# Interleaving VectorE's operations of two blocks, and keeping twenty-one rows of x, in the final part of a mixture-of-experts kernel

### Which function is being tuned?

```python
def reference(...):
    x = hidden_states                                  # 8 x 4096 x 1024, float32
    # mixture of 8 experts, the two best weighted, on the normalised rows
    combine = ...                                      # top-2 of softmax(layernorm(x) @ gate_w)
    h = gelu(einsum('td,edf->tef', layernorm(x), w1) + b1)     # 1024 -> 4096
    y = einsum('tef,efd->ted', h, w2) + b2                     # 4096 -> 1024
    x = x + einsum('ted,te->td', y, combine)
    # dense layer with a 4-bit matrix, and a rank-16 addition
    n = layernorm(x)
    return x + n @ quantize_int4(kernel) + bias + (n @ a) @ b
```

### Which lines change?

VectorE's sum of a block is split in three (first sum, second sum, statistics), and the scaling and the final adds of other blocks are put between them. Twenty-one rows of x are kept rather than fourteen; the seven new ones are put over `stage` (four), `xg` (two) and `kst` (one), and are loaded as soon as these are last used, before the matrix.

```diff
@@ -69,7 +69,7 @@
 C_R, C_EB, C_TRI, C_J, C_IOTA, C_PS, C_W, C_EPS, C_NH, C_S = 0, 64, 128, 192, 208, 248, 250, 282, 283, 284
 NCONST = 286
 NT = 6
-NX = 14
+NX = 21
 B12 = NF + D
 
 
@@ -131,7 +131,7 @@
         xbuf = [put(f"xbuf{i}", 4096, F32, 64 + 16 * i) for i in range(2)]
         lnst = [put(f"lnst{i}", 4 * D, BF16, 96 + 8 * i) for i in range(4)]
         wqT = put("wqT", KD * D, BF16, 0)
-        xt = [put(f"xt{i}", D, F32, 16 + 4 * i) for i in range(NX)]
+        xt = [put(f"xt{i}", D, F32, 16 + 4 * (i - 7))[:, :] for i in range(7, NX)]
         ya = [put(f"ya{i}", D, F32, 72 + 4 * i) for i in range(NT)]
         yb = [put(f"yb{i}", D, F32, 96 + 4 * i) for i in range(NT)]
         tln = [put(f"tln{i}", D, BF16, 120 + 2 * i) for i in range(2)]
@@ -151,6 +151,9 @@
         hot = [stage[:, i * 512:(i + 1) * 512] for i in range(16)]
         kst = sb("kst", [128, D], F32)
         wqp = sb("wqp", [128, D], BF16)
+
+        xt = ([stage[:, 2 * D * i:2 * D * (i + 1)].bitcast(F32) for i in range(4)]
+              + [xg[i][:, :].bitcast(F32) for i in range(2)] + [kst[:, :]] + xt)
         gate_bf = sb("gate_bf", [128, KD * E], BF16)
         a_bf = sb("a_bf", [128, KD * 16], BF16)
         bb_bf = sb("bb_bf", [17, D], BF16)
@@ -435,13 +438,19 @@
                     y.dma_start(wq_d[:, h * D:(h + 1) * D], wqp[:, :]).then_inc(wq_out, 16)
                 if u == NU - 1:
 
+                    for h in range(2):
+                        y.wait_ge(stage_done[h], u)
+                    y.wait_ge(xtr_done, 2 * NU)
+                    y.wait_ge(kst_done, 16)
+                    for i in range(7):
+                        y.dma_start(xt[i], x_d[i * 128:(i + 1) * 128, :]).then_inc(xt_in[i], 16)
                     y.wait_ge(wq_out, 16 * 8)
                     y.wait_ge(p2_done, 32 * u + 4)
                     y.dma_start(wqT[:, :], wq_d).then_inc(wq_in, 16)
-                    for i in range(NX):
-                        if i % 4 == 0:
-                            y.wait_ge(p2_done, 32 * u + 4 * (2 + i // 4))
-                        y.dma_start(xt[i][:, :], x_d[i * 128:(i + 1) * 128, :]).then_inc(xt_in[i], 16)
+                    for i in range(7, NX):
+                        if i % 4 == 3:
+                            y.wait_ge(p2_done, 32 * u + 4 * (1 + i // 4))
+                        y.dma_start(xt[i], x_d[i * 128:(i + 1) * 128, :]).then_inc(xt_in[i], 16)
                 for s in range(2):
                     y.wait_ge(yev_done, 4 * u + 2 * s + 2)
                     y.dma_start(ys_d[u * BT + s * 128:u * BT + (s + 1) * 128, :], ysb[s][:, :]
@@ -450,7 +459,7 @@
                 y.wait_ge(out_done, 2 * (i + 1))
                 y.dma_start(y_d[i * 128:(i + 1) * 128, :], ot[i % 4]).then_inc(y_out[i % 4], 16)
                 if i + NX < NSB:
-                    y.dma_start(xt[i % NX][:, :], x_d[(i + NX) * 128:(i + NX + 1) * 128, :]
+                    y.dma_start(xt[i % NX], x_d[(i + NX) * 128:(i + NX + 1) * 128, :]
                                 ).then_inc(xt_in[i % NX], 16)
             for k in range(4):
                 y.wait_ge(y_out[k], 16 * ((NSB + 3 - k) // 4))
@@ -895,16 +904,21 @@
                     v.engine_nop().then_inc(kst_done, 1)
                     v.engine_nop().then_inc(wqp_done, 1)
 
-            def t_sum(i):
-                k, r, m = i % NX, i % NT, i % 2
+            def t_first(i):
+
+                k, r = i % NX, i % NT
                 v.wait_ge(xt_in[k], 16 * (i // NX + 1))
                 v.wait_ge(ya_in[r], 16 * (i // NT + 1))
-                own.sig(v.scalar_tensor_tensor(xt[k][:, :], ya[r][:, :], wgt[0][:, i:i + 1], xt[k][:, :],
-                                               ALU.mult, ALU.add))
-                own.wait()
+                own.sig(v.scalar_tensor_tensor(xt[k], ya[r][:, :], wgt[0][:, i:i + 1], xt[k], ALU.mult, ALU.add))
+
+            def t_second(i):
+                k, r = i % NX, i % NT
                 v.wait_ge(yb_in[r], 16 * (i // NT + 1))
-                own.sig(v.scalar_tensor_tensor(xt[k][:, :], yb[r][:, :], wgt[1][:, i:i + 1], xt[k][:, :],
-                                               ALU.mult, ALU.add))
+                own.wait()
+                own.sig(v.scalar_tensor_tensor(xt[k], yb[r][:, :], wgt[1][:, i:i + 1], xt[k], ALU.mult, ALU.add))
+
+            def t_stats(i):
+                k, m = i % NX, i % 2
                 own.wait()
                 for h in range(2):
                     own.sig(v.bn_stats(stats[:, m * 48 + h * 6:m * 48 + h * 6 + 6], xt[k][:, h * 512:(h + 1) * 512]))
@@ -958,16 +972,22 @@
             y_rows(NU - 1)
             for p in range(2):
                 v.wait_ge(ys_out[p], 16 * NU)
-            t_sum(0)
+            t_first(0)
+            t_second(0)
+            t_stats(0)
             for i in range(NSB + 2):
-                if i >= 2:
-                    t_out(i - 2, 0)
+                if i + 1 < NSB:
+                    t_first(i + 1)
                 if i < NSB:
                     t_scale(i)
                 if i >= 2:
+                    t_out(i - 2, 0)
+                if i + 1 < NSB:
+                    t_second(i + 1)
+                if i >= 2:
                     t_out(i - 2, 1)
                 if i + 1 < NSB:
-                    t_sum(i + 1)
+                    t_stats(i + 1)
 
 
         def scalar_program(s):
@@ -1053,7 +1073,7 @@
                 s.wait_ge(tnmr_done, i + 1)
                 if i >= 2:
                     s.wait_ge(ttr_done, i - 1)
-                s.activation(tln[i % 2][:, :], xt[i % NX][:, :], AF.Identity, bias=nmr[i % 2][:, 0:1],
+                s.activation(tln[i % 2][:, :], xt[i % NX], AF.Identity, bias=nmr[i % 2][:, 0:1],
                              scale=rstd[i % 2][:, 0:1]).then_inc(tln_done, 1)
                 if i:
                     t_rT(i - 1)
```

More of the change, by code:

```diff
@@ L896, in quantise @@
                     v.engine_nop().then_inc(wqp_done, 1)
-            def t_sum(i):
-                k, r, m = i % NX, i % NT, i % 2
+            def t_first(i):
+                k, r = i % NX, i % NT
                 v.wait_ge(xt_in[k], 16 * (i // NX + 1))
                 v.wait_ge(ya_in[r], 16 * (i // NT + 1))
-                own.sig(v.scalar_tensor_tensor(xt[k][:, :], ya[r][:, :], wgt[0][:, i:i + 1], xt[k][:, :],
-                                               ALU.mult, ALU.add))
+                own.sig(v.scalar_tensor_tensor(xt[k], ya[r][:, :], wgt[0][:, i:i + 1], xt[k], ALU.mult, ALU.add))
+            def t_second(i):
+                k, r = i % NX, i % NT
+                v.wait_ge(yb_in[r], 16 * (i // NT + 1))
                 own.wait()
-                v.wait_ge(yb_in[r], 16 * (i // NT + 1))
-                own.sig(v.scalar_tensor_tensor(xt[k][:, :], yb[r][:, :], wgt[1][:, i:i + 1], xt[k][:, :],
-                                               ALU.mult, ALU.add))
+                own.sig(v.scalar_tensor_tensor(xt[k], yb[r][:, :], wgt[1][:, i:i + 1], xt[k], ALU.mult, ALU.add))
+            def t_stats(i):
+                k, m = i % NX, i % 2
                 own.wait()
```

### Where does the old version spend its time?

The page is one execution under the profiler, slowest core; times in us unless marked ns, Lnnn a source line. Parts: engine busy times, 40 slices in busy tenths (PEclk is TensorE's granted clock), DMA queues, the critical chain, the costliest instruction groups (busy, mean ns, idle before and its releaser), DMA issues.

```text
span 2652.3 us, 44817 instructions; the slowest of 8 cores (2641.3 to 2652.3 us)
## 1 busy us (share of the span) xinstructions
PE 2449.3 (92%) x17369; PEld 1633.3 (62%) x17369; DVE 566.0 (21%) x1079; ACT 695.6 (26%) x1496; POOL 822.2 (31%) x804
## 2 busy tenths in 40 slices
PE   2357999999999999999999999999999999996887
PEld 2334666666666666666666666666666666663333
DVE  4750111111111111111110100111101011103887
ACT  4511222222222222222222222222222222222443
POOL 0012333333333333333333333333333333212331
PEclk9768999999999999999999999999999999998999
DMA  7588149537911693259213941781395111027993
GB/s 228 160 171 159 45 104 181 123 75 139 182 45 53 131 183 78 67 103 212 71 37 69 192 112 46 133 184 40 91 175 108 37 33 53 25 90 235 309 319 136
DMA packets 147025, 327.24 MB, mean 123 GB/s; under 512 B 82035, under 2 KB 82419, under 8 KB 130052
## 3 DMA queue, kind: packets, MB, share of 16 engines
q0 software_dynamic: 112928, 211.79, 40.6%
q1 hardware_dynamic: 33892, 112.59, 12.1%
HBM read 1428.30 MB, written 68.16 MB: 564 GB/s over the span
## 4 chain that ended last, share of the span: by engine, by line
PE 86%; DVE 3%; DMA 3%; another core or an unknown queue 2%; issue 2%; ACT 2%; DVEq 0%; SPq 0%; ACTq 0%; POOL 0%; POOLq 0%
PE P L517 40%; PE Y L534 40%; PE Y L566 3%; DMA ln<-lnst 1%; DMA xbuf<-x 1%; PE T L498 1%; DVE stats L645 1%; PE Y L570 1%; DVE stats L910 1%; DVE xt L906 1%; DVE xt L902 0%; ACT tln L1056 0%; PE Y L488 0%; ACT hT L991 0%
## 5 line engine op out<-in xcount | busy, mean ns | idle before, releaser
L517 PE MATMUL P<-xT,W 128*128 128x256 bf16 x9984 | 1145.4, 273 | 0.9 <-DVE xT L843 0.9
L534 PE MATMUL Y<-W,hT 128*128 128x512 bf16 x4992 | 1128.2, 379 | 0.0
L517 PEld LDWEIGHTS P<-xT,W 128*128 128x128 bf16 x9984 | 975.9, 98 | 164.8 <-issue 1.2
L326 POOL DMA_INDIRECT W<-wcat,idx_w x532 | 552.8, 1039 | 1347.1 <-PE Y L534 720.3
L1028 ACT ACTIVATE hT<-P,b 128x256 bf16<-128x256 f32 x1248 | 523.9, 471 | 1690.9 <-PE P L517 1678.3
L534 PEld LDWEIGHTS Y<-W,hT 128*128 128x128 bf16 x4992 | 488.4, 98 | 522.6
L843 DVE COPY xT<-T 128x1024 bf16<-128x1024 bf16 x78 | 53.9, 691 | 1258.7 <-PE T L498 1257.5
L852 DVE TENSOR_TENSOR ysb<-Y,b 128x512 f32<-128x512 f32 x156 | 100.6, 687 | 460.1 <-PE Y L534 460.1
L862 DVE COPY W<-stage 128x4096 bf16<-128x4096 bf16 x76 | 92.9, 1223 | 236.6 <-PE Y L534 172.6
L566 PE MATMUL Y<-wqT,tlT 128*128 128x512 bf16 x512 | 124.4, 387 | 0.0
L309 POOL DMA_INDIRECT xg<-ln,idx_x x78 | 75.2, 964 | 87.2 <-DMA ln<-lnst 66.4
(11 more groups left out here) (145 smaller groups left out, 659.2 us busy)
## 6 DMA issues: line engine op xcount, KB each, us to landing
ys<-ysb SPq DMA_DIRECT2D x78, 512.0 KB
xbuf<-x SPq DMA_DIRECT2D x32, 512.0 KB, 7.3
W<-wcat POOLq DMA_DIRECT2D x8, 2048.0 KB, 39.2
xt<-x SPq DMA_DIRECT2D x32, 512.0 KB, 9.9
W<-wcat,idx_w POOLq DMA_INDIRECT x532
ln<-lnst SPq DMA_DIRECT2D x8, 1024.0 KB, 9.3
kst<-fk SPq DMA_DIRECT2D x16, 512.0 KB
y<-ysb SPq DMA_DIRECT2D x16, 512.0 KB
```

The costliest lines, as they stand in the source:

```text
L326: g.indirect_dma_start(W[c][:, half * 4096:(half + 1) * 4096], None, wcat_d, bass.IndirectOffsetOnAxis(ap=whalf(u, c, half), axis=0), boun ...
L517: ins = pe.matmul(P[q % 3][:, fl % 2 * BT:(fl % 2 + 1) * BT], W[c][:, k * CF + fl * 128:k * CF + (fl + 1) * 128], xT[u % 2][:, k * BT:(k + ...
L534: ins = pe.matmul(Y[2 * s + m][:, :], hT[n % 3][:, fj * BT + s * 128:fj * BT + (s + 1) * 128], W[c][:, 4096 + fj * D + m * 512:4096 + fj * ...
```

### How long did it take before?

| what | value |
|---|---|
| the profiled execution's own time | 2653.82 us |
| its span, slowest core (core 1) | 2652.3 us |
| spans of the 8 cores | 2641.3 to 2652.3 us |
| granted TensorE clock, mean of the cores | 0.976 to 0.978 |
| DMA in the final part | 61.05 MB, mean 252 GB/s |
| first sum, L902 (VectorE, x32) | 1277 ns each |
| second sum, L906 (x32) | 1285 ns each |
| statistics, L910 (x64) | 685 ns each |
| aggregate, L914 (x32) | 209 ns each |
| shift, L921 (x32) | 159 ns each |
| final add, L929 (x64) | 690 ns each |
| loads of x in the final part | 18, 512 KB each, median 12.6 us to landing |

### What was predicted before the run?

The prediction took VectorE's 5.6 plus 0.2 us a block as the bound: 23 us less over 31 blocks and about 2 at the start make 25, less 5 for DMA, so 20 us gained: 2636 us, range 2626 to 2648.

### What happened to the run time?

New time over old: 0.9907, so faster.

The changed kernel takes 2631.6 us (median of 5 runs) where the kernel before takes 2656.88 us. The ratio is 0.9907, with a 95% interval of 0.9882 to 0.9932, so about 25 us are gained. The ratios, and from here on the medians of the kernels too, are of undisturbed runs alone, without those in which half of the chip showed a lower clock; so taken, the changed kernel has a median of 2630.1 us (5 runs, 2624.7 to 2638.6).

What follows compares the result with a forecast made beforehand.

Steps and rivals of the forecast that it cites:

- the two moves: Last 236 us: an add goes between dependent operations, and the next block's first sum over ScalarE's round trip.
- a loop of final add, sums, normalisation and matmuls: Final part: about 13 us for two blocks, shrinking to some 10.5 us once the sums no longer stand in it.
- VectorE's floor: Final part: VectorE's 5.6 plus 0.2 us a block become the bound after the change.
- 0.75 us a step: Final part: each block takes 0.75 us less, over 31 blocks 23 us.
- DMA can't keep the pace; 5 us off: First 14 blocks of the final part: DMA can't keep a pace of 5.8; gather buffers absorb most, 5 us lost.
- Seven loads fewer, 3.7 MB: Final part: 21 kept rows leave 11 x loads rather than 18; DMA needs about 175 us, under VectorE's 180.
- early loading: Before the final part: the loads of seven rows fall where DMA is idle, and cost nothing.
- 2 us at the start: Start of the final part: block 2's normalisation no longer behind an add that waits for matmuls, about 2 us gained.
- The way to the other side: Final part: stores and x loads crowd out gathers, holding up final adds and matmuls; about 2665 us, slower 0.03.
- 25 less 5: Final part: 25 us gained by steps and start, 5 us taken off for DMA, 20 us gained.

### Why was the prediction right, and where its terms were off?

The prediction said 2636 us, with a range of 2626 to 2648, and faster; measured were 2631.6 us and a ratio of 0.9907 (0.9882 to 0.9932). The direction held, and so did the two moves by which the prediction had the time fall. Two large terms were mis-sized, both too small, and since one is a gain and the other a loss they cancelled in part; that the forecast came out within 5 us of the measured time is to that extent luck.

**Main cause.** The change took out nearly all of the time in which VectorE stood within its own order of operations. Before it, the steps of blocks 5 to 15 (a step runs from one block's first sum to the next one's) took 6.30 and 6.53 us in turn on the slowest core; now they take 5.29 us. Of the 6.30 us, 0.55 were spent at the round trip through ScalarE for the inverse of the standard deviation: VectorE's one-column shift can start only 1.22 us after the aggregate, and one final add did not fill that time. Another 0.45 us were spent between the two sums and the statistics, each of which needs the one before. In every other step VectorE stood another 0.25 us for TensorE's product. The next block's first sum now fills the round trip, and the final adds stand between the dependent operations. The parts hang together: with the shift put back ahead of that sum, and the adds left between the sums, the step was 6.43 us, and the kernel took 2649.1 us, where the kernel before took 2655.8 beside it and the changed one 2630.1. The steps of the 31 blocks add up to 204.6 us before, 199.7 with that exchange and 174.7 as changed (means of the 8 cores).

**That a loop of final add, sums, normalisation and matmuls ran through two blocks, and that taking the sums out of it frees the pace.** There was such a loop, but it held back little. Before the change VectorE stood 5.8 us for products on the slowest core from 2453 to 2640 us, in 15 waits, against 10.8 us for ScalarE's answer in 28. In a pair of steps of 12.83 us the loop accounts for the 0.25 us in which VectorE stood for the product; VectorE's own order alone took 12.6. In the exchange just told the sums are out of the loop, and the step stays at 6.43 us, so a shorter loop was not enough either.

**VectorE's floor, put at 5.6 us of work plus 0.2.** This is the term that was furthest off. Measured: 5.29 us, the wait of 0.17 us included, and TensorE has no gap in such a step either. The prediction took TensorE's own work rightly as about 5.3 us, but called it no bound; in the changed kernel that work fills the step just as VectorE's does, and which of the two sets it was not tested. For VectorE it added up recorded durations (they come to 5.69 us rather than 5.6), but a 1.28 us operation is followed by the next after 1.20 us where nothing is waited for. Over the 26 steps after the first five the change without late loads of x saves 31.2 us (169.4 to 138.2) where 0.75 us a step gave 19.5. By the Trainium skill, Perfetto Trace Analysis, section Optimizing Scalar/DVE Operations, a VectorE operation on SBUF has about 60 ns of data-access overhead, and the recorded latency is about twice that, since the half in which the write is acknowledged overlaps with the next instruction. The trace shows an overlap of about 80 ns (1.28 less 1.20 us).

**DMA can't keep the pace; 5 us off.** Right in kind, too small, and at another place. The prediction had the shortage in the first 14 blocks, at a step of 5.8 us. (Its total for DMA, about 175 us, is 179 by its own numbers: 11 blocks at 6.7 and 21 at 5.0.) With six gather buffers, four output buffers and 21 rows ahead, VectorE kept the full pace up to about block 15 (54.2 us for ten blocks, 53.1 with the loads of x left out), and the debt was paid in blocks 15 to 20: 33.2 us against 26.4. In all it cost at most 8.9 us of steps, 174.7 against 165.8; 0.8 of these lie in blocks 0 to 5, where one core also stood for another reason (below). On the slowest core the final adds stood up to 3.15 us for the store of an output buffer.

**Seven loads fewer, 3.7 MB.** The prediction used this to let DMA follow, not as a gain of its own, and that held. With the rows alone and the old order the steps did not shrink (207.2 us against 204.6), and the ratio was 0.9976 (0.9953 to 1.0). With the new order alone, fourteen rows kept, the kernel took 2636.2 us, ratio 0.9925 (0.9897 to 0.9953), and its steps 186.5 us. In the profiled executions the rows on top of the order are worth 11.8 us of steps, about what 3.67 MB take at 315 GB/s (11.6). Over all 6 and 5 executions they are worth 7.9 us on the mean core and 6.1 us of the kernel's time, and the intervals of the two ratios overlap; so the order alone brought some three quarters of the gain. Their early loading did not fall where DMA is idle: on the slowest core DMA was at a share of 0.91 from 2380 to 2400 us before the change and is at 1.00 now. It cost nothing that shows all the same: with the early loads the first sum starts at 2419.5 to 2422.4 us, without them at 2419.9 and 2421.8.

**2 us at the start.** With five steps at 0.75 us the prediction had 5.75 us less for blocks 0 to 5; measured are 6.8 on the mean core, 35.2 to 28.4. On the slowest core it was 0.9 us (34.9 to 34.0): ScalarE stood 8.74 us there before a small copy, and VectorE 7.61 us for ScalarE.

**The way to the other side.** Stores and loads of x that hold up the final adds did appear, and also gathers that came late, but together they took 9 us of the 39 that the steps would have lost without the late loads (204.6 to 165.8), not all of it.

In sum, the prediction had 25 less 5, and the steps lost 38.8 less 8.9, or 29.9 us. Then 2.5 us went to a later start of the final part, which lies within what executions of the same code differ by, and 1.1 to a longer end, which the prediction left out (26.3 us on the mean core). The slowest core, which sets the time, gained 22.2 us in the profiled execution.

### What carries over to other kernels?

Look in the timeline of an in-order engine for an operation that waits for another engine's answer, and put there independent work of the next block that is as long as the round trip: here 1.28 us of work over 1.22 us. Then the shorter independent operations are free to stand between operations that need each other. Of the two moves the second alone brought nothing to the steady step, and the first alone was not run. With the second alone the step went from 6.30 and 6.53 us in turn to 6.43, since the add had been taken out of the round trip; with both it went to 5.29 wherever DMA did not hold it up. Take an engine's floor from start to start of operations that wait for nothing, not from the sum of their durations. A full DMA says nothing on whether DMA sets the time: fewer bytes brought nothing that shows while VectorE was slow, and some 8 us on the mean core once it was not. Buffers delay the shortage by many blocks rather than avoid it.

### What did the runs show of the hardware that was not expected?

With the same bytes at about 315 GB/s, issuing the late loads of x from ScalarE rather than SyncE moved VectorE's waits from stores to gathers. In one execution each, the steps of blocks 5 to 20 add up to 87.3 and 87.4 us.

ScalarE stood for some us at the first copies of the final part, on a few cores, and not always the same ones. Its timeline on core 1 of the changed kernel:

```profile
2439.23 1.24 ACT L1076 ACTIVATE tln<-stage,nmr,rstd 128x1024 bf16<-128x1024 f32 x1 [0.36 <-issue]
2449.21 0.27 ACT L1066 ACTIVATE rT<-P 16x128 bf16<-16x128 f32 x1 [8.74 <-remote]
```

The profile names no releaser in the core ("remote"). The other cores of this execution wait 2.3 to 3.9 us at that copy, mostly for TensorE. Waits so marked of over 5 us were 12.28, 6.45 and 5.61 us on cores 5, 4 and 7 of the kernel with the new order alone, 10.28 and 9.43 us on cores 5 and 4 of that with the rows alone, and 5.84 and 5.27 us on cores 5 and 7 of that without late loads; the kernel before has none over 3.05. In the first two kernels, as in the changed one, these cores are the slowest of their run; in the last they are the two fastest. DMA was full in these stretches (a share of 0.98 on core 1 from 2440 to 2449 us), but it was so on cores without the wait too (1.00 on core 2). The cause was not tested and stays open.
